# Decoder layer on Trainium2: the last pair of attention heads in other PSUM banks and another order, and the last residuals reordered

**Trace summary.** The page is one execution under the profiler, slowest core; times in us unless marked ns, Lnnn a source line. Parts: engine busy times, 40 slices in busy tenths (PEclk is TensorE's granted clock), DMA queues, the critical chain, the costliest instruction groups (busy, mean ns, idle before and its releaser), DMA issues.

```text
span 1277.7 us, 21198 instructions
## 1 busy us (share of the span) xinstructions
PE 1256.6 (98%) x6900; PEld 844.6 (66%) x6900; DVE 922.2 (72%) x1816; ACT 794.0 (62%) x1061; POOL 768.3 (60%) x445
## 2 busy tenths in 40 slices
PE   8999999999999999999999999999999999999996
PEld 6887856666666666656665666657566655677775
DVE  6888877656775767477577756784766777778887
ACT  3444457655665656566656655574656676788885
POOL 2532368967876679487768767794877687100000
PEclk9999999999999999999999999999999999999999
DMA  6311220001100110010011001100200110021101
GB/s 221 116 67 50 69 66 18 4 1 34 37 2 17 33 19 0 17 50 2 0 33 35 0 17 33 19 0 17 50 2 0 34 18 17 14 70 50 49 17 50
DMA packets 99391, 43.08 MB, mean 34 GB/s; under 512 B 77168, under 2 KB 82048, under 8 KB 99344
## 3 DMA queue, kind: packets, MB, share of 16 engines
q1 hardware_dynamic: 98528, 39.33, 12.4%
q0 software_dynamic: 816, 3.15, 0.7%
HBM read 29.59 MB, written 12.58 MB: 33 GB/s over the span
## 4 chain that ended last, share of the span: by engine, by line
PE 92%; DVE 3%; POOL 2%; issue 1%; ACT 1%; DMA 1%; SPq 0%; POOLq 0%; DVEq 0%
PE ps L1400 17%; PE ps L1375 15%; PE ps L48 12%; PE ps L50 11%; PE ps L49 11%; PE ps L1391 4%; PE ps L1379 4%; PE ps L1436 2%; PE ps L1435 2%; PE ps L1437 2%; PE ps L1412 2%; PE ps L1829 2%; PE ps L1830 2%; PE ps L747 1%; PE ps L57 1%
## 5 line engine op out<-in xcount | busy, mean ns | idle before, releaser
L1200 DVE CUSTOM_DVE_ANT_0 junk<-ps,mask 128x512 bf16<-128x512 f32 x504 | 315.0, 687 | 87.7 <-PE ps L1391 86.3
L1066 ACT ACTIVATE prob<-ps,mcol 128x1024 f32<-128x1024 f32 x256 | 282.2, 1117 | 128.9 <-PE ps L1379 124.0
L981 POOL TENSOR_TENSOR acc<-acc,prob 128x1024 f32<-128x1024 f32 x126 | 300.6, 2385 | 11.5 <-POOL acc L981 0.4
L978 POOL TENSOR_TENSOR acc<-prob 128x1024 f32<-128x1024 f32 x63 | 150.6, 2391 | 193.9 <-ACT prob L1066 192.9
L1400 PE MATMUL ps<-prob,v_b 128*64 128x512 f32 x1024 | 244.5, 598 | 0.0
L995 POOL TENSOR_TENSOR acc_lo<-acc,acc_hi 128x1024 f16<-128x1024 f32 x63 | 136.5, 2167 | 5.1
L1400 PEld LDWEIGHTS ps<-prob,v_b 128*64 128x64 f32 x1024 | 67.8, 136 | 107.4 <-issue 73.7
L1375 PE MATMUL ps<-q_hi,k_hi 64*128 64x512 f32 x512 | 114.3, 442 | 1.8 <-issue 0.7
L1379 PE MATMUL ps<-shift,ones_r 64*128 64x512 f32 x512 | 101.8, 392 | 0.1
L1375 PE MATMUL ps<-q_hi,k_lo 64*128 64x512 f32 x512 | 101.4, 391 | 0.0
L1375 PE MATMUL ps<-q_lo,k_hi 64*128 64x512 f32 x512 | 101.4, 390 | 0.0
(11 more groups left out here) (265 smaller groups left out, 2927.6 us busy)
## 6 DMA issues: line engine op xcount, KB each, us to landing
shift<-nmx SPq DMA_DIRECT2D x512, 0.5 KB, 2.0
x_in<-in_xT SPq DMA_DIRECT2D x8, 512.0 KB, 3.7
x_scratch<-x_a SPq DMA_DIRECT2D x8, 512.0 KB, 2.9
raw<-in_cT SPq DMA_DIRECT2D x8, 512.0 KB, 3.7
raw<-x_scratch SPq DMA_DIRECT2D x8, 512.0 KB, 3.9
y<-x_scratch SPq DMA_DIRECT2D x8, 512.0 KB, 3.7
y_scratch<-y SPq DMA_DIRECT2D x8, 512.0 KB, 2.8
outT<-x SPq DMA_DIRECT2D x7, 512.0 KB, 2.8
```

What stands on the lines that cost most here:

```text
L978: pool.tensor_tensor(total, prob[:, 0], prob[:, 1], ALU.add).then_inc(acc_out, 1)
L981: pool.tensor_tensor(total, total, prob[:, kt], ALU.add).then_inc(acc_out, 1)
L1066: act.activation(prob[:, i].rearrange("p h t -> p (h t)"), SCORE[i % 2].rearrange("p h t -> p (h t)"), ACT.Exp, scale=SCALE, bias=mcol[:, ...
L1200: dve.tensor_tensor_reduce(junk[:, t % 2, h], SMAX[t % 2][:, h], mask[:], -1.0, -LOWEST, ALU.add, ALU.min, nmx[:, p % 2, t, h:h + 1]).then ...
```

**Starting point.**

| | before |
|---|---|
| time, median of 3 runs | 1280.46 us (1279.95 to 1281.04) |
| profiled execution, own time | 1279.73 us |
| its span | 1277.7 us |
| PE (TensorE matmul) busy | 1256.6 us, 98% |
| DVE (VectorE) busy | 922.2 us, 72% |
| ACT (ScalarE) busy | 794.0 us, 62% |
| POOL (GpSimd) busy | 768.3 us, 60% |
| PE's share of the chain that ended last | 92% |

**Computes.**

```python
def _L0_xattn_ref(q_in, k_in, v_in, key_mask, Wq, bq, Wk, bk, Wv, bv, Wo, bo):
    ...
    a = jnp.einsum('bmhd,bnhd->bhmn', qw, kw) / jnp.sqrt(jnp.float32(QSIZE))
    a = jnp.where(key_mask[:, None, None, :], a, -jnp.inf)
    a = jax.nn.softmax(a, axis=-1)
    o = jnp.einsum('bhmn,bnhd->bmhd', a, vw).reshape(B, M, HEADS * KSIZE)
    return o @ Wo + bo

def _L0_ffn_ref(x, fast_b, w_fc, w_proj, u, v, gate):
    ...
    h = _bitlinear(x, w_fc) + gate * (x @ v.T @ fast_b.T @ u.T)
    r = jnp.maximum(h, 0.0)
    return _bitlinear(r * r, w_proj)
x = _layernorm(x + _L0_attn_ref(...), axis=-1)
x = _layernorm(x + _L0_xattn_ref(x, ctx_1024, ctx_1024, mask_BxS2_bf1, ...), axis=-1)
x = _layernorm(x + _L0_ffn_ref(x, ...), axis=-1)
```

**Change tried.** The last pair of the last batch gets code of its own on TensorE, VectorE and ScalarE. Its four groups of scores are in banks 6-7, 2-3, 0-1 and 6-7, its weighted values in bank 4 and its sums in bank 7. TensorE computes the third group of scores after the copy of the previous pair's values, and multiplies the values of the first three key tiles before the previous pair's sums. The attended_hi and attended_lo of pair 5 (counted from 0) move into the last pair, those of pair 6 to its end on VectorE and behind the first hidden tile on ScalarE. VectorE's sums over keys are interleaved with them. GpSimd's copy of the ternary weights waits for these sums. The last sums come behind four hidden tiles, not three. In the tail, VectorE takes the residuals of the late half before the deviation of the early half.

```diff
@@ -885,6 +885,8 @@
     FIRST_VAL, VAL = (ps[:, 4, :], ps[:, 5, :]), (ps[:, 4, :], ps[:, 7, :])
     OUT = (ps[:, 4, :], ps[:, 7, :])
     LAST_OUT = (f.HIDDEN[0], DEN)
+    LAST_SCORE = (ps[:, 6:8, :], ps[:, 2:4, :], ps[:, 0:2, :], ps[:, 6:8, :])
+    LAST_PV, LAST_DEN = f.OUT
 
     def per_pair(b, p):
 
@@ -1020,6 +1022,7 @@
                 g = per_pair(b, p)
                 if last and p == PAIRS - 1:
                     pool.wait_ge(q_ps, PAIRS * B)
+                    pool.wait_ge(last_sum_out, 3)
                     f.ternary(pool)
                     break
                 add_key_tiles(g, 1, first and p == 0)
@@ -1055,7 +1058,7 @@
     @block.scalar
     def _(act):
 
-        def exps(b, g, i, first):
+        def exps(b, g, i, first, banks=None):
             act.wait_ge(st_ps, 4 * g + i + 1)
             if i == 0:
                 act.wait_ge(mcol_out, b + 1)
@@ -1063,30 +1066,31 @@
                 if i == 0:
                     act.wait_ge(pv_ps, g)
                 act.wait_ge(acc_out, 3 * g - 3 + max(i, 1))
-            act.activation(prob[:, i].rearrange("p h t -> p (h t)"), SCORE[i % 2].rearrange("p h t -> p (h t)"),
+            banks = SCORE[i % 2] if banks is None else banks
+            act.activation(prob[:, i].rearrange("p h t -> p (h t)"), banks.rearrange("p h t -> p (h t)"),
                            ACT.Exp, scale=SCALE, bias=mcol[:, i:i + 1]).then_inc(exp_out, 1)
 
-        def values_copied(g, par, first):
+        def values_copied(g, par, first, bank=PV):
             act.wait_ge(pv_ps, g + 1)
             if not first:
                 act.wait_ge(norm_out, g - 1)
-            act.activation(pvc[:, par], PV, ACT.Copy).then_inc(pvc_out, 1)
-
-        def reciprocal_estimate(g, first):
+            act.activation(pvc[:, par], bank, ACT.Copy).then_inc(pvc_out, 1)
+
+        def reciprocal_estimate(g, first, bank=DEN):
             act.wait_ge(den_ps, g + 1)
             if not first:
                 act.wait_ge(newton, 2 * g)
-            act.activation(recip0[:], DEN, ACT.Ln).then_inc(log_out, 1)
+            act.activation(recip0[:], bank, ACT.Ln).then_inc(log_out, 1)
             act.wait_ge(log_out, g + 1)
             act.activation(recip0[:], recip0[:], ACT.Exp, scale=-1.0).then_inc(recip0_out, 1)
 
-        def attended_hi(b, g, p, first):
+        def attended_hi(b, g, p, first, bank=DEN):
             act.wait_ge(norm_out, g + 1)
             if p == HALF:
                 act.wait_ge(o_ps, 2 * DK * b + DK)
             if p == 0 and not first:
                 act.wait_ge(o_ps, 2 * DK * b)
-            act.activation(att_hi[:, p % HALF], DEN, ACT.Identity, bias=c["bv"][:, p:p + 1]).then_inc(att_hi_out, 1)
+            act.activation(att_hi[:, p % HALF], bank, ACT.Identity, bias=c["bv"][:, p:p + 1]).then_inc(att_hi_out, 1)
 
         def keys_hi(g, p, bank=KEY):
             act.wait_ge(k_ps, g + 1)
@@ -1119,6 +1123,9 @@
                 nxt = not (last and p == PAIRS - 1)
                 nxt2 = not (last and p >= PAIRS - 2)
                 p2 = (p + 2) % PAIRS
+                if last and p == PAIRS - 1:
+                    last_pair(b, g)
+                    break
                 for i in range(NT):
                     exps(b, g, i, head)
                 if p == PAIRS - 2 and not last:
@@ -1128,9 +1135,9 @@
                 values_copied(g, p % 2, first and p < 2)
                 if first and p == 1:
                     act.wait_ge(la.stored, 16 * B)
-                if p > 0:
+                if p > 0 and not (last and p == PAIRS - 2):
                     attended_hi(b, g - 1, p - 1, first)
-                elif not first:
+                elif p == 0 and not first:
                     attended_hi(b - 1, g - 1, PAIRS - 1, False)
                 if nxt2:
                     keys_hi(g + 2, p2)
@@ -1145,6 +1152,14 @@
                 if p == PAIRS - 1 and not last:
                     act.wait_ge(pv_ps, PAIRS * (b + 1))
                     values_out(b + 1, range(2 * NT))
+
+        def last_pair(b, g):
+            for i in range(NT):
+                if i == NT - 1:
+                    attended_hi(b, g - 2, PAIRS - 3, False)
+                exps(b, g, i, False, LAST_SCORE[i])
+            reciprocal_estimate(g - 1, False)
+            values_copied(g, 1, False, LAST_PV)
 
         act.wait_ge(la.vec_in, 16 * 5)
         act.wait_ge(la.f_step, 3 * DK + DK)
@@ -1164,12 +1179,13 @@
         batch(B - 1, False, True)
 
         def last_reciprocal():
-            reciprocal_estimate(PAIRS * B - 1, False)
+            reciprocal_estimate(PAIRS * B - 1, False, LAST_DEN)
 
         def last_attended():
-            attended_hi(B - 1, PAIRS * B - 1, PAIRS - 1, False)
+            attended_hi(B - 1, PAIRS * B - 1, PAIRS - 1, False, LAST_DEN)
 
         ca.last_reciprocal_estimate, ca.last_attended_hi = last_reciprocal, last_attended
+        ca.next_to_last_attended_hi = lambda: attended_hi(B - 1, PAIRS * B - 2, PAIRS - 2, False)
 
     @block.vector
     def _(dve):
@@ -1206,22 +1222,22 @@
                 dve.tensor_tensor_reduce(junk[:, t % 2, h], FIRST_SMAX[t % 2][h], mask[:], -1.0, -LOWEST, ALU.add,
                                          ALU.min, nmx[:, 0, t, h:h + 1]).then_inc(nm_out, 1)
 
-        def reciprocal(g):
+        def reciprocal(g, bank=DEN):
             dve.wait_ge(recip0_out, g + 1)
-            dve.tensor_tensor(DEN, DEN, recip0[:], ALU.mult).then_inc(newton, 1)
+            dve.tensor_tensor(bank, bank, recip0[:], ALU.mult).then_inc(newton, 1)
             dve.wait_ge(newton, 2 * g + 1)
-            dve.scalar_tensor_tensor(out=DEN, in0=DEN, scalar=2.0, in1=recip0[:], op0=ALU.subtract,
+            dve.scalar_tensor_tensor(out=bank, in0=bank, scalar=2.0, in1=recip0[:], op0=ALU.subtract,
                                      op1=ALU.mult).then_inc(newton, 1)
 
-        def normalise(g, p):
+        def normalise(g, p, bank=DEN):
             dve.wait_ge(newton, 2 * g + 2)
             dve.wait_ge(pvc_out, g + 1)
-            dve.scalar_tensor_tensor(out=DEN, in0=pvc[:, p % 2], scalar=-1.0, in1=DEN, op0=ALU.mult,
+            dve.scalar_tensor_tensor(out=bank, in0=pvc[:, p % 2], scalar=-1.0, in1=bank, op0=ALU.mult,
                                      op1=ALU.mult).then_inc(norm_out, 1)
 
-        def attended_lo(g, p):
+        def attended_lo(g, p, bank=DEN):
             dve.wait_ge(att_hi_out, g + 1)
-            dve.scalar_tensor_tensor(out=att_lo[:, p % HALF], in0=DEN, scalar=c["bv"][:, p:p + 1],
+            dve.scalar_tensor_tensor(out=att_lo[:, p % HALF], in0=bank, scalar=c["bv"][:, p:p + 1],
                                      in1=f32(att_hi[:, p % HALF]), op0=ALU.add, op1=ALU.subtract).then_inc(att_out, 1)
 
         def keys_lo(g, p, bank=KEY):
@@ -1249,11 +1265,11 @@
 
         total = f.y3
 
-        def last_key_sums(g):
-            dve.wait_ge(exp_out, 4 * g + 2)
-            dve.tensor_tensor(total[:], prob[:, 0], prob[:, 1], ALU.add).then_inc(last_sum_out, 1)
-            for kt in (2, 3):
-                dve.wait_ge(exp_out, 4 * g + kt + 1)
+        def last_key_sums(g, kt):
+            dve.wait_ge(exp_out, 4 * g + kt + 1)
+            if kt == 1:
+                dve.tensor_tensor(total[:], prob[:, 0], prob[:, 1], ALU.add).then_inc(last_sum_out, 1)
+            else:
                 dve.wait_ge(last_sum_out, kt - 1)
                 dve.tensor_tensor(total[:], total[:], prob[:, kt], ALU.add).then_inc(last_sum_out, 1)
 
@@ -1280,16 +1296,13 @@
                 if p == PAIRS - 1 and not last:
                     prepare_mask_columns(b + 1, False)
                 if last and p == PAIRS - 1:
-                    f.split2_lo(dve, 0, 0)
-                    last_key_sums(g)
+                    last_pair(g)
+                    break
                 if not (first and p == 0):
                     reciprocal(g - 1)
                     normalise(g - 1, (p - 1) % PAIRS)
-                    if last and p == PAIRS - 1:
-                        last_high_sums(g)
-                    attended_lo(g - 1, (p - 1) % PAIRS)
-                if last and p == PAIRS - 1:
-                    last_low_sums()
+                    if not (last and p == PAIRS - 2):
+                        attended_lo(g - 1, (p - 1) % PAIRS)
                 if nxt2:
                     keys_lo(g + 2, p2)
                     queries_lo(g + 2, p2)
@@ -1307,6 +1320,18 @@
                     f.split2_hi(dve, 0, 0)
                 elif p == HALF:
                     projected_out(b, 0)
+
+        def last_pair(g):
+            f.split2_lo(dve, 0, 0)
+            last_key_sums(g, 1)
+            attended_lo(g - 2, PAIRS - 3)
+            last_key_sums(g, 2)
+            last_key_sums(g, 3)
+            last_high_sums(g)
+            reciprocal(g - 1)
+            normalise(g - 1, PAIRS - 2)
+            last_low_sums()
+            attended_lo(g - 1, PAIRS - 2)
 
         dve.wait_ge(la.vec_in, 16 * 5)
         for g in range(2):
@@ -1341,11 +1366,11 @@
```

(50 more changed lines are left out.)

**Predicted.** TensorE, busy 98% of the span and leading the chain of waits, was taken as the bound. 1280.5 - 2.5 (net around the last pair) - 0.6 (tail) = 1277.4 us, range 1276.3 to 1279.2.

**After the run.** The kernel needs nearly the same time, 0.36% less.

The changed kernel took 1276.64 us (median of 8 runs, 1275.62 to 1277.81) against 1280.76 us for the kernel before on the same chips (8 runs, 1279.95 to 1282.87). The ratio is 0.9964, 95% interval 0.9954 to 0.9975: by this ratio it is 4.6 us faster, interval 3.2 to 5.9 us (the two medians as they stand are 4.1 us apart). The forecast was 3.1 us faster, 1277.4 us, and its range ended at 1276.3 us.

The account below looks back on a forecast made before the run.

Parts of the forecast that it names:

- the tail: After the last projection: late residuals done inside VectorE's 1.6 us idle time; of their 0.9 us about 0.6 us stays saved.
- five waits: TensorE, 1060 to 1130 us: 0.7 + 0.5 + 0.3 us in the last pair, 0.8 + 0.7 us for the last sums.
- free banks: Last pair's scores on TensorE: no waits for copied values, att_lo or first exponentials, so 1.5 us should go.
- a fourth hidden tile ahead of the last sums: TensorE before the last sums: about 1.4 us of matmuls run ahead, low sums just in time, saving another 1.5 us.
- The forecast's danger: VectorE's sums stay about 2.5 us each beside GpSimd, new waits outgrow old: about 1281.5 us; chance of slower 0.04.
- the size of the waits: TensorE around the last pair: the waits' listed idle time, 3.0 us together, taken as what can be saved.
- the hold at the third ReLU: Hidden tiles: ScalarE has 0.7 us more work before the ReLU freeing a bank; TensorE probably waits about 0.5 us.

**Why the forecast fell short.**

**The main cause.** The kernel is faster because TensorE, busy 98% of the span, lost five waits around the last pair of heads. The first group of scores no longer waits for bank 0 to be emptied, the second for the att_lo of pair 5, or the fourth for the exponential that frees its banks; and the last sums come when their inputs are there. By the starts of the same matmuls, the last pair takes 11.23 us instead of 12.77, and the stretch from the first hidden tile to the feed-forward projection 12.84 us instead of 14.50: 3.2 us. The new order of the tail adds 0.5 us. With the old order of the tail put back alone the kernel took 1277.01 us, still at a ratio to the kernel before of 0.9964 (0.9950 to 0.9977); the new order of the tail alone, on the old kernel, took 1279.99 us, a ratio of 0.9990 (0.9980 to 0.9999). So the gain is mainly that of the waits.

**Right: which waits go.** The forecast said that free banks and a fourth hidden tile ahead of the last sums would remove all five waits, and all are gone. The parts that were undone answer to it. With the scores back in two pairs of banks (1277.43 us) two waits came back and TensorE reached the hidden tiles 0.80 us later. With the last sums behind three tiles (1276.10 us) it lost 0.5 us; with their old bank as well (1277.43 us), 1.33 us. The remaining 1.1 us of the 3.2 us, among them the wait for the att_lo of pair 5 and what the new orders of VectorE and ScalarE add, no run took back by itself. The forecast's danger, that VectorE's sums would keep their pace beside GpSimd and come late, did not come true: its three sums over keys took 1.9 us each (5.7 us together), against 6.6 us in the kernel before.

**Right: the tail.** It was put at 0.6 us: the late residuals would fill idle time, delay the first deviation by 0.3 us and bring the second forward. The first deviation came 0.4 us later (1.06 us behind the first mean instead of 0.63 us). The second deviation starts 0.57 us earlier, counted from the first mean, and the tail took 8.66 to 8.96 us in five traces with the new order and 9.25 to 9.56 us in three with the old one. The changed kernel's own profile shows 0.49 us: its last variance matmuls took 1.02 us where the kernel before had 0.70, with the granted clock at 0.54 from 1267 to 1269 us. With these matmuls equally long, the new order saved 0.6 us.

**Wrong: the size of the waits.** This is the step that failed. The forecast took 3.0 us for the five, the idle times that the profile lists (3.1 us unrounded), as their full price. The starts of the matmuls say 3.8 us. An unbroken row of matmuls starts one every 0.23 us, each drawn 0.39 us long; the idle time in front of a late one begins at the drawn end of the last, which left out 0.07 to 0.19 us of each wait, 0.14 us on average. With the score banks put back, idle times promised 0.59 us and the starts moved by 0.80.

**Not there, but only just: the hold at the third ReLU.** The forecast took off 0.5 us because ScalarE has more to do ahead of the ReLU that frees a bank for the seventh hidden tile. No wait is listed there. ScalarE and TensorE in the changed kernel:

```profile
1094.45 0.69 ACT L1093 ACTIVATE att_hi<-ps,bv 128x512 fp32r<-128x512 f32 x1 [0.52 <-DVE ps L1235]
...
1098.90 0.58 ACT L1643 ACTIVATE relu<-ps 128x512 f32<-128x512 f32 x1
...
1099.54 0.50 PE L48 MATMUL ps<-cx_hi_even,wfc_hi 128*128 128x512 f32 x1
```

That ReLU ends at 1099.48 us and the tile starts 0.06 us later, at 1099.54. That is also the distance at which another wait was released (the att_lo of pair 6 ended at 1097.58 us in the kernel before, and the sums that waited for it started at 1097.64). So the ReLU was what the tile waited for last, but TensorE had come just then, 0.22 us behind the matmul ahead; only the next start is 0.11 us late. TensorE had come that late because the low sums had held it 0.6 us before. ScalarE's row from 1094.45 us on has no idle time up to that ReLU and begins with a wait for VectorE, not for TensorE. So without the low sums' wait TensorE would have come 0.6 us earlier and, as an estimate from these starts, would have stood some 0.5 us at this ReLU, if VectorE's row had stayed as it is. No run tried it.

**Missed: GpSimd's low sums.** They hold TensorE in the pair by 0.6 us from start to start (0.4 us of idle time), which the forecast did not take off. GpSimd in the changed kernel, in pair 5 and in pair 6:

```profile
1072.46 0.22 POOL L992 TENSOR_TENSOR acc_hi<-acc,ones_w 128x16 f16<-128x16 f32 x1
...
1073.73 2.15 POOL L997 TENSOR_TENSOR acc_lo<-acc,acc_hi 128x1024 f16<-128x1024 f32 x1
...
1084.08 1.09 POOL L992 TENSOR_TENSOR acc_hi<-acc,ones_w 128x16 f16<-128x16 f32 x1
...
1086.21 3.00 POOL L997 TENSOR_TENSOR acc_lo<-acc,acc_hi 128x1024 f16<-128x1024 f32 x1
```

The same two operations took 1.7 us longer in pair 6. Half of that was there in the kernel before, whose second operation took 2.99 us as well; its first took 0.22 us, and TensorE did not wait. There VectorE's split of the hidden input (line 265) began just behind the first operation, in the changed kernel ahead of it:

```profile
1084.49 0.22 POOL L990 TENSOR_TENSOR acc_hi<-acc,ones_w 128x16 f16<-128x16 f32 x1
...
1084.78 1.99 DVE L265 TENSOR_TENSOR cx_lo_even<-x_even,cx_hi_even 128x1024 fp32r<-128x1024 f32 x1
...
1085.76 2.99 POOL L995 TENSOR_TENSOR acc_lo<-acc,acc_hi 128x1024 f16<-128x1024 f32 x1
```

```profile
1082.80 2.28 DVE L265 TENSOR_TENSOR cx_lo_even<-x_even,cx_hi_even 128x1024 fp32r<-128x1024 f32 x1
```

The change took the att_lo of pair 5 out from ahead of this split, so the split starts earlier and the small operation falls into it. In all five profiles of the new order it took 1.08 or 1.09 us, in all three of the old one 0.22 us. In the changed kernel the two operations stand beside VectorE's split of the hidden input (1082.80 to 1085.08) and its first sum over keys (1085.30 to 1087.21), which have two SBUF inputs each. Each began with 1.00 us of the VectorE operation still to run, and took 0.87 and 0.85 us longer. Without the first 0.87 us the low parts would have been done at 1088.3 us, before TensorE asked for them at about 1088.7 us; so the new place of the split is enough to explain the wait. The Trainium skill, page "SBUF — State Buffer", section "SBUF: two separate sides", says that VectorE operations with two SBUF inputs and GpSimd operations that read SBUF take turns at a shared pair of ports. The trace agrees: 1.09 us for what takes 0.22 us elsewhere. That this is the cause here is argued from the overlap; no run moved the split alone.

The sum around the last pair is then 3.8 - 0.6 = 3.2 us, where the forecast had 3.0 - 0.5 = 2.5 us. By parts this working is 0.1 us off either way (1.4 us in the last pair, where 1.54 us were measured, and 1.8 us behind it, where it was 1.66 us). The missed wait of 0.6 us took the place of the hold of 0.5 us, so these two nearly cancel, by luck; what is left of the error is the price of the five waits.

**Missed: what the waits do to the clock.** The profile that the forecast rested on was an execution without a fall of the clock behind the waits. In two of three profiled executions with the old program up to there the granted clock fell to the lower level for some 3 us behind the last sums, and the same matmuls took 1.6 us more (16.09 and 16.11 us instead of 14.50). In none of the five profiled executions of the changed kernel and of its variants with a part put back did it fall there. The profiles without a fall explain 3.7 us, which would make 1276.8 us, still inside the forecast's range of 1276.3 to 1279.2 us; the other 0.9 us of the 4.6 us (interval 3.2 to 5.9 us) took the time to 1275.9 us, outside it, and their cause stays open. Falls of 1.6 us in a part of the old kernel's executions would fill that gap if they came in over half of them. How large a part is not shown: mean clocks of 0.996 or less, in 22 of its 50 executions, come with 1.2 us more on average and 1.5 us more by the median, but they also count what happens at the start and at the end of the program, and with only the tail changed it was 1 execution of 10. And 3.7 us is within the interval already.

**Not from the change.** The two profiles differ by 0.46 us before the change acts, and other executions by up to 2.0 us (1079.1 to 1081.2 us at pair 6's weighted values, in kernels that are alike up to there). In the second profile of the kernel before, the first four gate matmuls took 2.04 us where the first had 1.16, so it begins in the first 15 us.

**What to carry to other kernels.**

Price a wait of TensorE by the starts of its matmuls, the late start less the start that an unbroken row would have, and not by the idle time listed, which was 0.07 to 0.19 us short for each of five waits. When an operation of VectorE moves, look at what GpSimd does beside it: an operation of 0.22 us took 1.09 us here, and TensorE waited for its chain. When a next stage falls away, look at what its buffers could do for the last pass of the loop: here the banks of the missing maxima removed waits worth 0.8 us of 3.2, and the order of work around the last sums 1.3 us. Where two changes remove the same wait, undo them together as well: the tile order was worth 0.5 us alone, 1.3 us with the bank.

**What the hardware showed beyond the forecast.**

A few short waits in a row, none above 0.9 us, were followed in two of three profiled executions by about 3 us at the lower clock (matmul starts 0.43 us apart instead of 0.23), which cost 1.6 us, about as much as the two waits ahead of it (0.87 and 0.89 us). With the last sums back in their old bank and behind three hidden tiles (1277.43 us), one wait of 1.48 us in the same place, counted by starts, was not followed by a fall in the profiled execution.
